# Attention with a routed gate: five projections in stage one, x added last, two subtractions and one rounding moved

**Profile.** The page is one execution under the profiler, slowest core; times in us unless marked ns, Lnnn a source line. Parts: engine busy times, 40 slices in busy tenths (PEclk is TensorE's granted clock), DMA queues, the critical chain, the costliest instruction groups (busy, mean ns, idle before and its releaser), DMA issues.

```text
span 419.9 us, 15123 instructions
## 1 busy us (share of the span) xinstructions
PE 382.7 (91%) x4772; PEld 320.4 (76%) x4772; DVE 336.6 (80%) x860; ACT 321.5 (77%) x718; POOL 272.9 (65%) x364
## 2 busy tenths in 40 slices
PE   0989999999878999999999999999999999999764
PEld 0868999999745678887888877888878888876553
DVE  3558999998576888888788887888878888788761
ACT  1345778877618899898988989989899898988760
POOL 4215777676103878778877788877887778887521
PEclk9988999999979999999999999999999999999985
DMA  8433555565133333234242343323434234342110
GB/s 249 126 121 131 169 189 184 175 195 183 38 90 77 98 82 92 84 89 112 76 121 82 85 111 95 99 82 85 110 87 108 82 84 115 83 116 76 46 33 25
DMA packets 50953, 45.02 MB, mean 107 GB/s; under 512 B 5939, under 2 KB 40548, under 8 KB 50916
## 3 DMA queue, kind: packets, MB, share of 16 engines
q1 hardware_dynamic: 47650, 42.39, 36.0%
q10 hardware_dynamic: 3266, 2.16, 1.8%
HBM read 11.80 MB, written 4.19 MB: 38 GB/s over the span
## 4 chain that ended last, share of the span: by engine, by line
PE 61%; POOL 17%; issue 6%; ACT 5%; DVE 4%; DMA 2%; SPq 2%; POOLq 1%; ACTq 0%; DVEq 0%
POOL big L478 16%; PE bank L1096 8%; PE bank L945 7%; PE bank L923 6%; PE bank L1079 5%; PE bank L1098 5%; PE bank L1147 4%; PE bank L1123 4%; PE bank L1149 3%; PE bank L1148 3%; PE bank L933 3%; ACT big L569 2%; PE bank L1124 2%; PE bank L913 2%; PE bank L1127 2%
## 5 line engine op out<-in xcount | busy, mean ns | idle before, releaser
L478 POOL TENSOR_TENSOR big<-big 128x512 f16<-128x512 f32 x120 | 150.4, 1266 | 4.2 <-ACT big L578 1.6
L830 DVE TENSOR_REDUCE neg_max<-bank 128x2 f32<-128x512 f32 (+1 forms) x192 | 130.6, 684 | 24.5 <-PE bank L1098 23.2
L569 ACT ACTIVATE big<-bank 128x512 f32<-128x512 f32 x192 | 112.2, 594 | 24.7 <-PE bank L1124 24.2
L578 ACT CAST big<-big 128x512 f16<-128x512 f32 x192 | 114.1, 614 | 0.0
L1147 PE MATMUL bank<-v_w,big 128*128 128x33 f16 x768 | 68.4, 178 | 11.0 <-POOL big L478 6.0
L1147 PEld LDWEIGHTS bank<-v_w,big 128*128 128x128 f16 x768 | 61.2, 96 | 22.2 <-POOL big L478 8.7
L1096 PE MATMUL bank<-k_stack,q_stack 96*128 96x128 f16 (+1 forms) x512 | 73.8, 249 | 4.2 <-DMA q_stack<-q_lo 2.4
L467 POOL TENSOR_SCALAR_AFFINE_SELECT big<-big 128x512 f32<-128x512 f32 x64 | 40.7, 637 | 47.5 <-ACT big L569 47.5
L1149 PE MATMUL bank<-v_w,big 128*128 128x33 f16 x768 | 67.9, 177 | 0.0
L1148 PE MATMUL bank<-v_w,big 128*128 128x32 f16 x768 | 67.9, 177 | 0.0
L1148 PEld LDWEIGHTS bank<-v_w,big 128*128 128x128 f16 x768 | 60.2, 96 | 0.9
(11 more groups left out here) (167 smaller groups left out, 785.6 us busy)
## 6 DMA issues: line engine op xcount, KB each, us to landing
big<-big SPq DMA_DIRECT2D x32, 321.0 KB, 2.7
q_stack<-q_hi SPq DMA_DIRECT2D x64, 128.0 KB, 2.5
x_in<-L_attn_x SPq DMA_DIRECT2D x32, 128.0 KB, 2.3
q_stack<-q_lo SPq DMA_DIRECT2D x64, 64.0 KB, 2.2
x_in<-L_attn_x SPq DMA_DIRECT2D x16, 256.0 KB, 3.1
out<-zth SPq DMA_DIRECT2D x16, 256.0 KB, 3.1
v_w<-v_all SPq DMA_DIRECT2D x16, 132.0 KB, 2.1
k_stack<-k_parts SPq DMA_DIRECT2D x30, 64.0 KB, 2.1
```

The costliest lines, as they stand in the source:

```text
L478: nc.gpsimd.tensor_tensor(p_lo[:, b % 2, t, :], probs[:, t, :], p_hi[:, b % 2, t, :], ALU.subtract).then_inc(lo_rest, 1)
L569: nc.scalar.activation(probs[:, t, :], bank[4 + t % 2][:, :], ACT.Exp).then_inc(exp_ok, 1)
L578: nc.scalar.copy(p_hi[:, b % 2, t, :], probs[:, t, :]).then_inc(p_hi_ok, 1)
L830: nc.vector.tensor_reduce(neg_max[:, b % 2, blk, R * g + heads.start:R * g + heads.stop], bank[2 + u % 2][:, :].rearrange("p (h k) -> p h ...
```

**Timings so far.**

| | before |
|---|---|
| median of 3 runs | 423.0 us (422.3 to 430.38) |
| the profiled execution | 421.77 us, span 419.9 us |
| TensorE matmul busy | 382.7 us (91%) |
| VectorE busy | 336.6 us (80%) |
| ScalarE busy | 321.5 us (77%) |
| GpSimd busy | 272.9 us (65%) |

**Reference program.**

```python
xn = layernorm(x)
# attention with 8 query heads, 2 key/value groups, latent width 32
q = xn @ wq;  k = (xn @ wk_down) @ wk_up;  v = (xn @ wv_down) @ wv_up
s = softmax(causal(q k^T * 128 ** -0.5)) v @ wo
# feed-forward net whose expert is chosen for each sequence by its last position
sel = argmax(gelu(xn[:, -1] @ Wp1 + bp1) @ Wp2 + bp2)
h = gelu(xn @ W1[sel] + b1[sel])
g = silu(xn + 0.3 * ((h @ W2[sel] + b2[sel]) @ Wo + bo))
out = x + s * g
```

**Modification.** Queries of sequences 0 and 1 and keys of 0, 1 and 2 are made in steps 9 to 12 of stage one, which is unrolled to step 14 for it; the join makes the queries of 2 and 3 and the keys of 3. ScalarE runs one exponential on a single element at the end of the join. In stage two GpSimd adds x after the subtractions of tiles 4 and 5 instead of before, ScalarE rounds tile 4 ahead of the queries, and VectorE's two subtractions stand behind the maxima 1 and 3 instead of 2 and 4.

```diff
-        LAGS1, FIRST1 = 6, 10
+        LAGS1, FIRST1 = 6, 14
+        Q_EARLY, K_EARLY = {9: (0,), 11: (1,)}, {10: (0, 1), 12: (2,)}
+        OPENED = 4
-        def k_bank(b, looped):
-            return bank[0] if looped or b > BEGUN else bank[6]
+        def k_columns(b, looped):
+            if not looped and b < OPENED:
+                return bank[6][:, T * (b % 2):T * (b % 2) + T]
+            return bank[0][:, 0:T]
...
# GpSimd, step2
                     cut(s - 5, 5)
+                if live(s - 5, looped):
+                    remainder(s - 5, PU - 2)
+                    remainder(s - 5, PU - 1)
                 b = s - 7
                 if live(b, looped):
                     pool.wait_ge(sg_ok, b + o + 1)
...
                     nc.gpsimd.tensor_tensor(res[:, b % CYC, :, :], sg[:, b % 2, :, :], x_in[:, b % CYC, :, :], ALU.add).then_inc(res_ok, 1)
-                if live(s - 5, looped):
-                    remainder(s - 5, PU - 2)
-                    remainder(s - 5, PU - 1)
...
# ScalarE, step1 (VectorE has query_rest and key_rest in the same way)
+                if not looped:
+                    for b in Q_EARLY.get(s, ()):
+                        query_lead(b, 0, 0)
+                    for b in K_EARLY.get(s, ()):
+                        key_lead(b, 0, 0, False)
...
# ScalarE, step2
                     leading(s - 5, 3)
+                    leading(s - 5, 4)
                 b = s
-                if live(b, looped):
...
+                if live(b, looped) and b >= OPENED:
+                    query_lead(b, o, w)
                 if live(s - 5, looped):
-                    leading(s - 5, 4)
                     leading(s - 5, 5)
...
-            join(step1, step2)
+            join(step1, opened)
+            act.wait_ge(dve_const, 1)
+            nc.scalar.activation(warm[:, :], ones_row[:, 0:1], ACT.Exp).then_inc(warm_ok, 1)
...
# VectorE, step2
-                    if u == 3 and live(s, looped) and not first:
-                        remainder_q(s)
-                    if u in (2, 4) and live(s - 5, looped):
-                        units = {2: (0, 1, 2), 4: (3, 4, 5)}[u] if vector_takes_all(s - 5, looped) else {2: (0,), 4: (3,)}[u]
+                    if u in (1, 3) and live(s - 5, looped):
+                        units = {1: (0, 1, 2), 3: (3, 4, 5)}[u] if vector_takes_all(s - 5, looped) else {1: (0,), 3: (3,)}[u]
                         for t in units:
                             remainder(s - 5, t)
+                    if u == 3 and live(s, looped) and s >= OPENED:
+                        query_rest(s, o, w)
...
# TensorE
+            def opened(k):
+                pe.wait_ge(xT_lo_ok, B - 1)
+                pe.wait_ge(q_lo_ok, 2 + k)
+                queries(2 + k, 0)
+                if k == 1:
+                    pe.wait_ge(xT_lo_ok, B)
+                    pe.wait_ge(k_lo_ok, 3)
+                    keys(3, 0, False)
             def step1(s, o, w, looped):
+                if not looped:
+                    for b in Q_EARLY.get(s, ()):
+                        pe.wait_ge(xT_lo_ok, s - 2)
+                        pe.wait_ge(parts_step, 2)
+                        queries(b, 0)
+                    for b in K_EARLY.get(s, ()):
+                        pe.wait_ge(xT_lo_ok, s - 2)
+                        keys(b, 0, False)
...
+                    if not looped and s - 1 in Q_EARLY:
+                        pe.wait_ge(q_lo_ok, Q_EARLY[s - 1][-1] + 1)
+                    if not looped and s - 1 in K_EARLY:
+                        pe.wait_ge(k_lo_ok, K_EARLY[s - 1][-1] + 1)
```

More of the change, by code:

```diff
@@ L134, in layernorm_mla_attention_times_routed_ffn_gate @@
         sel_idx = sb("sel_idx", [B, 8], u32)
+        warm = sb("warm", [1, 1])
         x_in = sb("x_in", [128, CYC, TB, D])
@@ L169, in layernorm_mla_attention_times_routed_ffn_gate @@
         last_step = sem("last_step")
-        small_T, small_cp = sem("small_T"), sem("small_cp")
+        small_T, small_cp, warm_ok = sem("small_T"), sem("small_cp"), sem("warm_ok")
         last_T, last_cp = sem("last_T"), sem("last_cp")
@@ L224, in run, with join @@
                 step(s, 0, 0, False)
-        def join(step1, step2):
+        def join(step1, opened):
             for k in range(LEFT):
                 step1(B + LAGS1 - LEFT + k, 0, 0, False)
-                if k < BEGUN:
-                    step2(k, 0, 0, False)
+                if k < 2:
+                    opened(k)
         LEFT, BEGUN = 5, 3
-        LAGS1, FIRST1 = 6, 10
+        LAGS1, FIRST1 = 6, 14
         LAGS2, FIRST2 = 9, 10
         KQ_READ = {4: 8, 6: 12}
+        Q_EARLY, K_EARLY = {9: (0,), 11: (1,)}, {10: (0, 1), 12: (2,)}
+        OPENED = 4
         def uses(b, w, n):
@@ L459, in _ @@
             run(pool, step1, LAGS1, FIRST1, begun=FIRST1, left=LEFT)
+            def opened(k):
+                pass
             def step2(s, o, w, looped):
@@ L520, in _, with query_lead, key_lead @@
                               bank[2 + i][:, :].rearrange("p (e n) -> p e n", e=2), 0.3).then_inc(tab_cp, 1)
+            def query_lead(b, o, w):
+                if b >= CYC:
+                    for done in q_stacked[b % CYC // 2]:
+                        act.wait_ge(done, Q_STACK_DMAS * uses(b, w, CYC))
+                    act.wait_ge(q_lo_ok, b + o - CYC + 1)
+                act.wait_ge(q_ps, b + o + 1)
+                nc.scalar.copy(q_hi[:, b % CYC, :, :], bank[0][:, :].rearrange("p (g t) -> p g t", g=G)).then_inc(q_hi_ok, 1)
+            def key_lead(b, o, w, looped):
+                c = k_buf(b)
+                if b + 1 >= CYC:
+                    act.wait_ge(k_stacked[c // 2], K_STACK_DMAS * uses(b + 1, w, CYC))
+                act.wait_ge(k_ps, b + o + 1)
+                nc.scalar.copy(k_parts[:, 0, c, :], k_columns(b, looped)[0:G * L, :]).then_inc(k_hi_ok, 1)
             def step1(s, o, w, looped):
@@ L560, in _, with opened @@
             run(act, step1, LAGS1, FIRST1, begun=3, left=LEFT)
+            def opened(k):
+                query_lead(2 + k, 0, 0)
+                if k == 1:
+                    key_lead(3, 0, 0, False)
             def step2(s, o, w, looped):
@@ L610, in step2 @@
                 b = s
[L611 to L616, removed]
+                if live(b, looped) and b >= OPENED:
+                    key_lead(b, o, w, looped)
                 if live(s - 4, looped):
@@ L633, in _, with query_rest, key_rest, opened @@
         def _(dve):
+            def query_rest(b, o, w):
+                if b >= CYC:
+                    for done in q_stacked[b % CYC // 2]:
+                        dve.wait_ge(done, Q_STACK_DMAS * uses(b, w, CYC))
+                dve.wait_ge(q_hi_ok, b + o + 1)
+                nc.vector.tensor_tensor(q_lo[:, b % CYC, :, :], bank[0][:, :].rearrange("p (g t) -> p g t", g=G),
+                                        q_hi[:, b % CYC, :, :], ALU.subtract).then_inc(q_lo_ok, 1)
+            def key_rest(b, o, looped):
+                c = k_buf(b)
+                dve.wait_ge(k_hi_ok, b + o + 1)
+                nc.vector.tensor_tensor(k_parts[:, 1, c, :], k_columns(b, looped)[0:G * L, :], k_parts[:, 0, c, :],
+                                        ALU.subtract).then_inc(k_lo_ok, 1)
+            def opened(k):
+                query_rest(2 + k, 0, 0)
+                if k == 1:
+                    key_rest(3, 0, False)
             def step1(s, o, w, looped):
@@ L682, in step1 @@
                     nc.vector.tensor_tensor(stored(b, o, 1), bank[(0, 6)[b % 2]][:, 0:T], stored(b, o, 0), ALU.subtract).then_inc(xT_lo_ok, 1)
+                if not looped:
+                    for b in Q_EARLY.get(s, ()):
+                        query_rest(b, 0, 0)
+                    for b in K_EARLY.get(s, ()):
+                        dve.wait_ge(k_hi_ok, K_EARLY[s][-1] + 1)
+                        key_rest(b, 0, False)
                 b = s - 4
@@ L845, in divide @@
                                                 rden[:, b % 2, blk, :, None].to_broadcast([128, H, L]), ALU.mult).then_inc(yn_ok, 1)
[L847 to L862, removed]
-                    remainder_q(s)
-                    remainder_k(s)
                 for u in range(8):
@@ L869, in step2 @@
                         divide(s - 6)
-                    if u == 3 and live(s, looped) and not first:
-                        remainder_q(s)
-                    if u in (2, 4) and live(s - 5, looped):
-                        units = {2: (0, 1, 2), 4: (3, 4, 5)}[u] if vector_takes_all(s - 5, looped) else {2: (0,), 4: (3,)}[u]
+                    if u in (1, 3) and live(s - 5, looped):
+                        units = {1: (0, 1, 2), 3: (3, 4, 5)}[u] if vector_takes_all(s - 5, looped) else {1: (0,), 3: (3,)}[u]
                         for t in units:
                             remainder(s - 5, t)
-                    if u == 7 and live(s, looped) and not first:
-                        remainder_k(s)
+                    if u == 3 and live(s, looped) and s >= OPENED:
```

(45 more changed lines are left out.)

**Outcome.** The kernel now needs 1.6% more time.

The changed kernel takes 430.01 us (median of 4 runs, 427.0 to 433.07) against 422.82 us before: a ratio of 1.0162, 95% interval 1.0109 to 1.0215. It is slower, by 1.1 to 2.2%; whether by more than 2% stays unclear. Executions of one kernel scatter by some 6 us, at least in part from the setup (the first copy of the transposed x starts at 22.5 to 23.2 us in most traces, at 29.2 us in those of two experiments, one with a short and one with a long step), and two of the four executions of the changed kernel lie high, against one of four before; the low ones, 427.0 and 427.1 us against 422.3 to 423.0 us, are 4.4 us apart.

What follows compares the result with a forecast made beforehand. The prediction took the query stack to set the handover's end and TensorE (97.03 of 100 us busy) to fill the steady step. About 6.5 us gained at the handover and nothing counted in stage two gave 416.5 us, range 408 to 421.5.

Steps and rivals of the forecast that it cites:

- The first step of the argument on stage two: Steady step: TensorE waits some 0.3 us of 8.9 us for GpSimd's tile 5 subtraction; x last and tile 4 sooner remove it.
- The second: Steady step: VectorE's 0.68 us subtraction in front of maximum 2 makes TensorE wait about 0.45 us at unit 4.
- these two nearly cancel: Stage two: removed GpSimd wait (some 0.3 us) against new maximum 2 wait (about 0.45 us); nothing counted over some 28 steps.
- the sum of 6.5 us: Handover: gain of about 6.5 us from earlier first scores, less time at low clock, and ScalarE's 1.28 us moved into idle time.
- 3 us from earlier first scores: Handover: first query DMA near 110 us, so first scores about 3 us earlier, net of the stage-one charge.
- 2.5 us from the clock: Handover: shorter idle time spares part of the low-clock stretch (mean 0.66 between 120 and 130 us), counted at 2.5 us.
- about 1.3 us from the table load: Handover: the 1.28 us of ScalarE ahead of its first exponential move into idle time.
- Stage one was charged 3 us: Stage one: added subtractions of 2.6 us on VectorE and projections on TensorE with hardly any slack, charged 3 us.
- The rival named for a slower kernel, 429 us: Stage two: full maximum 2 wait, GpSimd's wait stays, 12.6 us over 28 steps; no own chance, slower by over 2% 0.06.

**Why the prediction was wrong.**

The prediction was 416.5 us and faster: 6.5 us gained at the handover between the stages, and nothing gained or lost in the steps of stage two. The kernel takes 430.01 us against 422.82 us. In the two traces the handover's lead is gone by the tenth sequence, and a step (one sequence of stage two) takes 8.961 us instead of 8.776 us, 5.2 us more over 28 steps.

The main cause of the slowdown is the order on VectorE. The change put the subtraction of tile 0 in front of maximum 2 and that of tile 3 in front of the queries' subtraction (the one that makes `q_lo`). TensorE's score unit 4 needs maximum 2 and its key matmuls need the queries' subtraction, and both now come later: TensorE waits about 0.27 us a step for the first and 0.2 us for the second, where it waited about 0.25 us for GpSimd before. With both subtractions put back and all else of the change kept, a step takes 8.517 us and the kernel 420.29 us. With only tile 0's subtraction put back a step stays at 8.960 us: the time freed at maximum 2 is waited for at the keys. With only the queries' subtraction moved ahead of tile 3's a step takes 8.805 us; with tile 0's put back as well it is 8.579 us and the kernel takes 415.58 us, 1.2 to 2.3% less than before. That is near the forecast of 416.5 us, but it comes mostly from the shorter step and not from the handover: in its trace the lead over the kernel before grows from 1.7 us at sequence 11 to 6.9 us at the last.

Point by point:

- The first step of the argument on stage two was right: with x added last and tile 4 rounded sooner, TensorE no longer waits for GpSimd's subtraction. It was put at 0.3 us a step; the runs give 0.285 us (8.802 us with all of stage two as before, 8.517 us with x last and tile 4 ahead).
- The second was right in kind: a subtraction of 0.68 us in front of maximum 2 makes TensorE wait. It was put at about 0.45 us and is smaller. With the queries' subtraction ahead of tile 3's, moving tile 0's from behind maximum 2 to the front of it takes the step from 8.579 to 8.805 us; over the undisturbed sequences 11 to 25 it is 8.471 to 8.794 us, 0.32 us.
- The step that failed in stage two is the claim that these two nearly cancel, so that nothing need be counted. The two do nearly cancel: with the queries' subtraction ahead of tile 3's, only these two are left and the step is 8.805 us against 8.776 us before. But the change has a third term: the other subtraction that moved, that of tile 3, came to stand in front of the queries' subtraction, whose result the keys wait for. That costs 8.961 - 8.805 = 0.156 us a step, 4.4 us over 28 steps. The prediction followed the first subtraction along VectorE's queue and not the second.
- Why the third term is so large is shown only in part. GpSimd's pair of subtractions, begun 1 to 1.5 us sooner in the step, now runs beside tile 3's subtraction, which takes 1.12 us in most steps, against 0.77 to 0.92 us before. With x and tile 4 put back it takes 0.79 to 1.00 us, the keys hardly wait, and the step is 8.835 us. But with tile 0's subtraction alone put back, tile 3's takes 0.71 us and the keys still wait, 0.33 us on average; there it is mostly tile 0's that is slow, with 0.96 us. In no run do both stand undisturbed ahead of the queries' subtraction. The slowness by itself is harmless: behind the queries' subtraction tile 3's took 1.63 us and the step was shorter.
- The step that failed at the handover is the sum of 6.5 us: 3 us from earlier first scores, 2.5 us from the clock and about 1.3 us from the table load. The scores were taken to run only after the last query DMA had landed, at 119.80; before the change the first of them already ran at 117.31, and that landing released the second group. Stage one was charged 3 us, and its last copy of transposed x starts 1.75 us later (107.59 against 105.84), 0.34 us of it from the setup. The first query DMA was put near 110 us and came at 109.47; the first scores came 3.0 us sooner (114.27 against 117.31), as forecast. But the first maximum came only 1.1 us sooner (116.93 against 117.99), as VectorE was still on stage one's gates: this wait the prediction did not have. The table load of 1.28 us did move off the path; the clock between 120 and 130 us rose from a mean of 0.66 to 0.78, and what that gave in time no run isolates. In all a lead of 3.2 us at the second sequence, about half of the forecast.
- And the lead was counted as kept. It was not: it was 0.0 us at sequence 9 (counted from 0). With only the handover changed and stage two as before, it went from 3.0 us at sequence 1 to 0.8 us at sequence 9, and the time is 422.49 us, ratio 0.9975 (0.9921 to 1.0028). In the chain of waits after, the scores of an early step wait for query DMAs that SyncE issues behind the maxima of two steps before. From 122 to 205 us TensorE waits 1.9 us in all for such DMAs after the change and 2.3 us with only the handover changed, and not at all before it; that is about the 2.2 us of lead lost in the latter. No run removed that wait, so that it is the cause is likely and not shown.
- The rival named for a slower kernel, 429 us, came near the time by luck: it had GpSimd's wait stay beside the wait on maximum 2, on top of a handover that kept its 6.5 us. GpSimd's wait went, and so did the lead.

The chain of waits after, where the early steps lose: the last query DMA of sequences 2 and 3 and of 4 and 5, and the scores right behind each.

```profile
129.26 2.21 DMA q_stack<-q_lo
...
131.52 0.39 PE bank L1135 x2
...
145.24 3.75 DMA q_stack<-q_lo
...
149.03 0.39 PE bank L1135 x2
```

**What to carry to other kernels.**

When an instruction moves up in an in-order queue, list all that it passes and ask of each who waits for its result. Where another engine waits for two results of the queue in turn, count both: with tile 3's subtraction in front of the queries', the place of tile 0's made no difference (8.961 and 8.960 us a step); with it behind, the place of tile 0's made 0.2 to 0.3 us. Two moves that help or cost little alone can meet: here, with the new handover in each case, GpSimd's and ScalarE's new order alone saved 0.285 us a step, VectorE's alone cost 0.03 us, and together they cost 0.16 us. A lead won at a handover counts only if the stage behind it does not wait for something else first.

**What the runs showed of the hardware.**

VectorE's subtraction of two SBUF tiles, at best 0.68 us, took 1.12 us in the changed kernel, where it began 0.6 us after GpSimd's pair. With the queries' subtraction ahead of it, it took 1.63 us: it began at 231.61, with the pair running from 230.42 to 232.69, and ended 0.55 us after the pair. The queries' subtraction, which has one input in PSUM, took 0.67 or 0.68 us in every run between 200 and 300 us, beside GpSimd or not. GpSimd's pair is slowed in turn: 2.72 us with the subtraction between its two instructions, 2.27 us with it behind them.

The Trainium skill, page "SBUF — State Buffer", section "Who interferes with whom", says that a VectorE instruction with two SBUF inputs contends with a GpSimd instruction that reads SBUF. The Trainium skill, page "SBUF — State Buffer", section "Summary: rules for kernel authors", adds that the second of the two to issue is blocked until the first finishes. The durations above agree: 1.63 us is the rest of GpSimd's pair (1.08 us) and 0.55 us, somewhat less than one undisturbed subtraction.

The table load that the single exponential drew ahead took 1.28 us after as before. The Trainium skill, page "ScalarE: Activation LUTs", section "What ACT_TABLE_LOAD costs", gives about 1283 ns for it, and the trace agrees.
